# Normalising before the last layer in four groups, beside the outputs of the layer before

### What does this kernel compute?

```python
h = jnp.maximum(_layernorm(x, axis=-1), 0.0)
...
out = jnp.tanh(state @ o1_W.T + o1_b) @ o2_W.T + o2_b    # end of the gated layer
x = x + out
h = jnp.maximum(_layernorm(x, axis=-1), 0.0)
Q = (h @ WQ.T)
K = (h @ WK.T)
V = (h @ WV.T)
```

### What does the change do?

The output bias is added to x before the first step of the gated layer, so that an output tile takes one VectorE instruction in place of two. The normalisation runs as a `NodeStream`, in four groups of four tiles, inside the gated layer's block, between the outputs. The last layer's weights are loaded there too, once the gates are done, and split there; only a small bias value is still loaded in the last layer. The third chunk's outputs come behind the fourth chunk's hidden products on TensorE. The core of the diff:

```diff
@@ class NodeValues @@
-    def __init__(self, c, name, tmp, sp_at=AT_SP):
+    def __init__(self, c, name, tmp, sp_at=AT_SP, small=None):
...
@@ gated_layer @@
-    y = c.view(F + 50 * KB, [2, D], F32)
+    final = S.final = NodeStream(c, "n3", F, small=F + 60 * KB)
+    w32 = S.w32 = c.view(W, [3 * FT * D + 1], F32)
...
+    qkv = S.qkv = Split(c, "w4", w32, S.w_hi, S.w_lo)
...
+        sp.wait_ge(gate_done, GT * NC * STEPS)
+        for m, name in enumerate(("L3_WQT", "L3_WKT", "L3_WVT")):
+            sp.dma_start(w32[:, m * FT * D:(m + 1) * FT * D].rearrange("p (t f) -> p t f", f=D),
+                         dram[name].rearrange("(t p) f -> p t f", p=P)).then_inc(w_loaded, 16)
...
+        sp.wait_ge(w_loaded, 16 * 7)
@@ tensor @@
                 if t >= 2:
-                    pe.wait_ge(y_made, t - 1)
+                    pe.wait_ge(x_made, t - 1)
...
         output(0)
         output(1)
-        output(2)
         hidden(3, 0)
         hidden(3, 1)
+        output(2)
+        pe.wait_ge(t_made, FT * NC)
+        pe.wait_ge(gate_read, 3 + GT * NC * STEPS)
+        final.turns(pe, 0)
+        final.turns(pe, 1)
         output(3)
+        final.turns(pe, 2)
+        final.turns(pe, 3)
@@ vector @@
-                if t >= 2:
-                    dve.wait_ge(x_made, t - 1)
-                nc.vector.scalar_tensor_tensor(y[:, t % 2, :], c.psum[:, 2 + t % 2, 0:D], osplit.unscale, o2_bias,
-                                               ALU.mult, ALU.add).then_inc(y_made, 1)
-                dve.wait_ge(y_made, t + 1)
-                nc.vector.tensor_tensor(x[:, t, :], y[:, t % 2, :], x[:, t, :], ALU.add).then_inc(x_made, 1)
+                dve.wait_ge(biased, t + 1)
+                nc.vector.scalar_tensor_tensor(x[:, t, :], c.psum[:, 2 + t % 2, 0:D], osplit.unscale, x[:, t, :],
+                                               ALU.mult, ALU.add).then_inc(x_made, 1)
...
         low_parts(0, 0)
+        for t in range(NT):
+            nc.vector.tensor_tensor(x[:, t, :], x[:, t, :], o2_bias, ALU.add).then_inc(biased, 1)
...
+        final.begin(dve)
+
+        def split_parts():
+            dve.wait_ge(w_loaded, 16 * 7)
+            yield from qkv.vector_steps(dve)
+
+        parts = split_parts()
         output(0)
         hidden_low(2)
+        final.stats(dve, 0, x_made)
         output(1)
+        final.lows(dve, 0)
+        next(parts)
+        final.stats(dve, 1, x_made)
         output(2)
+        final.lows(dve, 1)
         hidden_low(3)
+        final.keeps(dve, 0, 1)
+        next(parts)
+        final.stats(dve, 2, x_made)
+        final.keeps(dve, 1, 1)
         output(3)
+        final.lows(dve, 2)
+        final.stats(dve, 3, x_made)
+        final.lows(dve, 3)
+        final.keeps(dve, 2, 1)
+        for _ in parts:
+            pass
+        final.keeps(dve, 3, 1)
@@ gpsimd @@
+        qkv.gpsimd(pool)
@@ scalar @@
         hidden_high(2)
+        final.deviation(act, 0)
+        final.highs(act, 0)
         hidden(3, 0)
         hidden(3, 1)
         hidden_high(3)
+        final.deviation(act, 1)
+        final.highs(act, 1)
+        final.keeps(act, 0, 0)
+        qkv.scalar(act)
+        final.deviation(act, 2)
+        final.highs(act, 2)
+        final.keeps(act, 1, 0)
+        final.deviation(act, 3)
+        final.highs(act, 3)
+        final.keeps(act, 2, 0)
+        final.keeps(act, 3, 0)
@@ hard_attention_layer @@
-    nodes = NodeValues(c, "n3", F + 32 * KB)
-    split = Split(c, "w4", w32, w_hi, w_lo)
+    nodes, split = S.final, S.qkv
...
-            nodes.tensor(pe)
-            split.ready(pe)
-            nodes.ready(pe)
...
-            nodes.vector(dve, prepare())
-
+            dve.wait_ge(w_loaded, 16)
...
-            split.gpsimd(pool)
...
-            nodes.scalar(act, split.scalar)
-            act.wait_ge(nodes.low, NT)
```

More of the change, by code:

```diff
@@ L146, in __init__ @@
         self.centred = c.view(tmp, [NT, D], F32)
-        small = tmp + 16 * KB
+        small = tmp + 16 * KB if small is None else small
         self.stats_of = c.view(small, [NT, 6], F32)
@@ L1385, in gated_layer @@
     o2_bias = c.view(F + 48 * KB + 256, [D], F32)
-    y = c.view(F + 50 * KB, [2, D], F32)
+    final = S.final = NodeStream(c, "n3", F, small=F + 60 * KB)
+    w32 = S.w32 = c.view(W, [3 * FT * D + 1], F32)
+    S.w_hi, S.w_lo = c.view(W + 7 * KB, [3 * FT * D + 1], F16), c.view(W + 11 * KB, [3 * FT * D + 1], F16)
+    qkv = S.qkv = Split(c, "w4", w32, S.w_hi, S.w_lo)
     sem = lambda n: c.sem("r_" + n)
+    biased, w_loaded = sem("biased"), sem("w_loaded")
     b_loaded = sem("b_loaded")
@@ L1396, in gated_layer @@
     sp_kept = [sem(f"sp_kept{j}") for j in range(NC)]
-    o_made, t_made, t_high, t_low, y_summed, y_made, x_made = (
-        sem(n) for n in ("o_made", "t_made", "t_high", "t_low", "y_summed", "y_made", "x_made"))
+    o_made, t_made, t_high, t_low, y_summed, x_made = (
+        sem(n) for n in ("o_made", "t_made", "t_high", "t_low", "y_summed", "x_made"))
     CB, GB, TB = 2 * FT, 4, 7
@@ L1416, in sync @@
                                  transpose=True).then_inc(sp_kept[j], 16)
+        sp.wait_ge(gate_done, GT * NC * STEPS)
+        for m, name in enumerate(("L3_WQT", "L3_WKT", "L3_WVT")):
+            sp.dma_start(w32[:, m * FT * D:(m + 1) * FT * D].rearrange("p (t f) -> p t f", f=D),
+                         dram[name].rearrange("(t p) f -> p t f", p=P)).then_inc(w_loaded, 16)
+        for g in range(4):
+            sp.dma_start(w32[HD * g:HD * (g + 1), 3 * FT * D:3 * FT * D + 1], dram["L3_we"]).then_inc(w_loaded, 16)
+        sp.wait_ge(w_loaded, 16 * 7)
     def tensor(pe):
@@ L1781, in hard_attention_layer @@
     values = c.view(AT_SP, [NT, H, 2, HD], F16)
-    w32 = c.view(W, [3 * FT * D + 1], F32)
-    w_hi, w_lo = c.view(W + 7 * KB, [3 * FT * D + 1], F16), c.view(W + 11 * KB, [3 * FT * D + 1], F16)
+    w32, w_hi, w_lo = S.w32, S.w_hi, S.w_lo
     wp = [v[:, 0:3 * FT * D].rearrange("p (m k n) -> p m k n", m=3, k=FT) for v in (w_hi, w_lo)]
@@ L1826, in _ @@
         def _(sp):
[L1827 to L1831, removed]
             sp.dma_start(be, dram["L3_be"].partition_broadcast(P)).then_inc(w_loaded, 16)
@@ L1945, in _ @@
             link = Chain(dve, chain)
-            def prepare():
-                dve.wait_ge(w_loaded, 16 * 8)
-                yield from split.vector_steps(dve)
-            nodes.vector(dve, prepare())
+            dve.wait_ge(w_loaded, 16)
             link(nc.vector.tensor_scalar(k_bias, w32[:, 3 * FT * D:3 * FT * D + 1], split.scale, STATE_SCALE * DOWN,
@@ L1958, in _ @@
             dve.sem_inc(consts, 1)
-            dve.wait_ge(split.low, 1)
             for n in range(4 * NC):
```

### What does the profiler show before the change?

One profiled execution on the slowest core, in us unless ns is written; L12 is line 12 of the kernel. 1 busy time (PEld: TensorE's weight loads), 2 busy tenths in 40 slices (PEclk: granted clock), 3 DMA queues, 4 the chain that ended last, 5 costly groups with the idle time before them and its releaser, 6 DMA issues. The chain is left out here.

```text
span 1937.5 us, 32801 instructions
## 1 busy us (share of the span) xinstructions
PE 1702.0 (88%) x13088; PEld 926.2 (48%) x13088; DVE 1137.3 (59%) x1911; ACT 807.2 (42%) x792; POOL 643.6 (33%) x388
## 2 busy tenths in 40 slices
PE   4899899698999999999999999999999486676665
PEld 3789895354444444444444444444444242333333
DVE  6789797567133423352333423351335769999998
ACT  4899892212111211121111211121113257888887
POOL 0000000000255925564555725590558001232321
PEclk9989999799999999999999999999999788999999
DMA  7611100110000100010001100100000045655555
GB/s 274 230 45 48 45 25 2 36 50 22 3 1 7 27 12 1 1 33 12 1 1 22 23 1 1 22 13 11 1 1 1 17 98 104 112 114 110 111 112 109
DMA packets 187029, 89.94 MB, mean 46 GB/s; under 512 B 173195, under 2 KB 181003, under 8 KB 183565
## 3 DMA queue, kind: packets, MB, share of 16 engines
q1 hardware_dynamic: 186900, 88.07, 18.6%
HBM read 36.06 MB, written 3.74 MB: 21 GB/s over the span
## 5 line engine op out<-in xcount | busy, mean ns | idle before, releaser
L1000 PE MATMUL psum<-arena 128*128 128x512 fp8e4 x2816 | 615.4, 380 | 8.1 <-DVE arena L1542 7.5
L1445 PE MATMUL psum<-arena 128*128 128x512 f16 x2160 | 469.9, 379 | 3.4 <-ACT arena L1667 3.4
L1000 PEld LDWEIGHTS psum<-arena 128*128 128x128 f16 x2816 | 275.8, 98 | 342.6 <-issue 14.2
L1643 POOL TENSOR_SCALAR arena<-arena,uv 128x512 f32<-128x512 f16 x120 | 214.6, 1789 | 460.4 <-DVE psum L1551 448.8
L1445 PEld LDWEIGHTS psum<-arena 128*128 128x128 f16 x2160 | 211.0, 98 | 259.2 <-issue 5.3
L2004 DVE CUSTOM_DVE_ANT_0 arena<-psum,arena 128x1024 f32<-128x1024 f32 x256 | 302.0, 1250 | 2.3 <-issue 2.2
L1542 DVE SCALAR_TENSOR_TENSOR arena<-psum,arena 128x512 f16<-128x512 f32 x80 | 55.2, 690 | 366.4 <-ACT arena L1658 366.4
L2090 ACT ACTIVATE arena<-arena 128x2048 fp8e4<-128x2048 f32 x128 | 249.1, 1993 | 45.3 <-DVE arena L2004 45.3
L1904 PE MATMUL psum<-arena 128*128 128x512 f16 x512 | 159.4, 395 | 103.3 <-DVE arena L2004 96.2
L1667 ACT ACTIVATE arena<-psum,arena,scales 128x512 f32<-128x512 f32 x120 | 92.9, 777 | 357.7 <-DVE psum L1551 357.7
L1551 DVE TENSOR_TENSOR psum<-psum,arena 128x512 f32<-128x512 f32 x120 | 83.1, 696 | 265.3 <-PE psum L1445 201.3
(11 more groups left out here) (196 smaller groups left out, 1541.2 us busy)
## 6 DMA issues: line engine op xcount, KB each, us to landing
arena<-in_adj_dram SPq DMA_DIRECT2D x16, 1024.0 KB, 5.2
arena<-s_rows_dram SPq DMA_DIRECT2D x8, 1024.0 KB, 4.8
arena<-arena SPq DMA_DIRECT2D x48, 128.0 KB, 2.3
arena<-arena SPq DMA_TRANSPOSE x192, 3.0
arena<-in_x_dram SPq DMA_DIRECT2D x4, 512.0 KB, 5.5
out_dram<-arena SPq DMA_DIRECT2D x16, 128.0 KB, 2.0
arena<-in_L_WgT_dram SPq DMA_DIRECT2D x1, 1536.0 KB, 16.4
raw_dram<-arena SPq DMA_DIRECT2D x1, 1536.0 KB, 10.7
```

Of the source, the lines that this page charges most:

```text
L1000: mm = nc.tensor.matmul(c.psum[:, bank, :], values[:, j, k * P:(k + 1) * P], moving[b // FT][:, j, chunk * CH:(chunk + 1) * CH], start=(j ...
L1445: mm = nc.tensor.matmul(bank, mp[b][:, k, g * P:(g + 1) * P], mov, start=(first and n == 1), stop=(last and n == total))
L1643: nc.gpsimd.tensor_scalar(share, deg_in[:, chunk], uv[:, g:g + 1], None, ALU.mult).then_inc(parts_made, 1)
```

### How long did it take before?

| | |
|---|---|
| time, median of 3 runs | 1942.29 us (1940.66 to 1943.22) |
| the profiled execution's own time | 1939.32 us |
| its span | 1937.5 us |
| PE busy | 1702.0 us (88%) |
| DVE busy | 1137.3 us (59%) |
| ACT busy | 807.2 us (42%) |
| POOL busy | 643.6 us (33%) |
| mean granted clock of TensorE, share of full speed | 0.965 |

### What happened to the run time?

The kernel needs nearly the same time, 0.23% more.

The changed kernel takes 1945.18 us (median of 15 runs, 1943.36 to 1946.72) against 1940.41 us for the kernel before on the same chips: 1.0023 times as long, 95% interval 1.0015 to 1.0031, which is 4.8 us more (2.9 to 6.0). The profiled execution took 1945.9 us, with a span of 1943.9 us; the one of before took 1939.32 us.

What follows compares the result with a forecast made beforehand. VectorE was taken to bound the stretch: 40 us without waits, plus 8, 4 and 6 us of waits, given as about 56 against 52.84 us. That meant 3.2 us more, 1945.5 us, range 1938.5 to 1950.

Steps and rivals of the forecast that it cites:

- VectorE bounds the stretch, and its work falls from 42.5 to about 37.6 us: First output copy to first projection matmul: VectorE busy 42.49 of 52.84 us, loses 6.9 us of adds, gains 2 us.
- The pause between the layers, 2.6 us, only moves: The 2.55 us pause between the two layers stays and only moves behind the normalisation.
- Output tiles three and four of each group cost some 2 us of waiting, 8 us in all: These tiles wait until the first two are read, then cost TensorE 1.2 us each at the low clock.
- The second group's copies, about 4 us: They wait for ScalarE's four high parts of the third group, and the last outputs wait for those transposes: about 4 us.
- After the last factor some 6 us beyond VectorE's own work: Nothing left to overlap: four high parts, eight transpose-and-copy turns and the weight split, some 6 us beyond VectorE's work.
- The sum, "about 56 us": Stretch from first output copy to first projection matmul: about 56 us against 52.84, so 3.2 us more.
- Outside this stretch little moves: Outside first output copy to first projection matmul: early adds beside long neighbour sums, weight loads during the last outputs.
- The early adds fall beside neighbour sums: Early bias adds fall beside long neighbour sums; sixteen adds of 0.43 us, 6.9 us, leave the stretch.
- The rival: TensorE keeps full clock across gaps, tiles about 0.6 us, handoffs hide, 6 us of waits: about 1936 us; chance faster 0.18.

### Why was the prediction right in its direction and time, and where it was off?

The forecast was 1945.5 us, 3.2 us more than before, by longer waits of VectorE in the stretch between the first output copy and the first projection matmul. The changed kernel took 1945.18 us, 4.8 us more than 1940.41 us for the kernel before on the same chips. The nearness of the time is partly luck: the forecast started from 1942.29 us, 1.9 us above what the larger number of runs gave.

**The main cause.** The normalisation in four groups makes VectorE wait for TensorE and ScalarE. With the four groups undone alone (two groups after all outputs, everything else of the change kept) the kernel took 1938.0 us against 1940.08 us before, so the groups cost 6.9 us (the 4.77 us lost with them and the 2.08 us gained without them), and the stretch fell from 57.07 to 50.21 us. Of the 6.9 us of stretch 5.2 are idle time of VectorE and 1.7 its own added work. Of the idle time 2.7 us are longer waits for transposed tiles, 1.4 us longer waits for output tiles, and 1.1 us small. What each of these two waits is worth in this order of work was measured by mending it alone. Both make the last four output tiles wait less, so the 5.3 and 5.0 us of stretch that they gained overlap:

- *Output tiles at TensorE's lower clock.* The groups open gaps in TensorE's work; after 4.74 us of idling two tiles took 2.74 us at a granted clock of 0.50, where two others took 1.47 us at 1.00, the upper of its two levels (2.4 GHz). In the kernel before the last ten of the sixteen tiles ran at 1.00. With 52 matmuls added that nothing reads, the stretch's mean granted clock rose from 0.65 to 0.83 of full speed, VectorE's waits for output tiles fell from 9.1 to 4.2 us, and the kernel took 1940.06 us, as long as before (1940.08). The Trainium skill (TensorE: Matmul & The Clock Gate, Part 1: The HAM clock gate) says that TensorE runs at half rate unless recent activity has released its clock; the trace agrees, with 1.4 us a tile against 0.7 us (2.74/2 and 1.47/2).
- *The second group's late copies.* ScalarE made the high part of the weight split and the third group's high parts (which need that group's statistics from VectorE) before it copied the second group's transposed tiles, and the last chunk's outputs stood behind those tiles on TensorE. VectorE idled for 3.08 us in one piece. With these copies put ahead on ScalarE and VectorE, the stretch was 5.0 us shorter and the kernel took 1942.38 us against 1940.08 us before.

With the copies put ahead and 32 of the 52 added matmuls together, the stretch was 49.53 us and the kernel took 1937.44 us against 1940.2 us before: the four groups are then no longer behind the two (50.21 us and 1938.0 us).

**Point by point.**

- *VectorE bounds the stretch, and its work falls from 42.5 to about 37.6 us* (42.5 less 6.9 of adds, plus 2 of extra chains): 37.94 us measured. Right as an amount of work; that less of it also means less time did not hold (last point).
- *The pause between the layers, 2.6 us, only moves*: 2.97 us from the last copy to the first projection matmul. Right.
- *Output tiles three and four of each group cost some 2 us of waiting, 8 us in all*: 9.1 us. Right in size, and the reason, the low clock, holds: with the clock raised by added matmuls 4.2 us are left. In the first three chunks it is 1.9 to 2.0 us each, on tiles three and four; in the last one all four tiles wait, 3.2 us, because the second group's copies made them late.
- *The second group's copies, about 4 us*: 3.08 us in one wait, and 2.1 us fewer of these waits when mended. Right in kind, a little too large, and TensorE's wait is longer than four high parts: 6.55 us, as those parts themselves wait for statistics.
- *After the last factor some 6 us beyond VectorE's own work*: this term was mis-sized. From the end of the last factor (1560.80) to the last copy (1567.94) are 7.14 us, with VectorE busy for 4.93 of them: 2.2 us. The low parts, copies and the rest of the weight split, VectorE's own work, filled most of the time between the transposes.
- *The sum, "about 56 us"*: the terms as written, 40 + 8 + 4 + 6, make 58; the stretch took 57.07 us. The forecast was taken 2 us lower than its own terms; with 58 it would have been 1947.5 us, so this slip helped the time by luck. Measured, the listed terms make 55.3 us (37.94 of work, 2.97 of pause, 9.1, 3.08 and 2.2), and 1.8 us are small waits that were not listed.
- *"Outside this stretch little moves"*: not quite. In the profiled pair 1.35 us more went in the four gated steps, and 0.67 us because the last layer loads its one constant when ScalarE already needs it (3.50 against 2.83 us from the first projection matmul to ScalarE's first copy of a projection). The medians leave only 0.5 us outside the stretch (4.77 - 4.23), and the code ahead of it differs by more than these 2 us among the profiled executions.
- *The early adds fall beside neighbour sums*: they do, 5.45 us of VectorE with TensorE at work. But what they were to save was worth little: with the early adds alone VectorE worked 5.8 us less in the stretch, which became 0.2 us shorter, and the kernel took 1941.09 us against 1940.08 (ratio 0.9996 to 1.0015). VectorE's waits for output tiles rose from 1.5 to 6.6 us.

The rival, that TensorE keeps its clock and some 6 us of waits remain, was a true mechanism and not what this order of work gave: in the kernel as changed the output tiles behind the gaps ran at a granted clock of 0.50 to 0.52.

### What carries over to other kernels?

Interleaving a stage into another pays only if the order of each engine lets the next one start: write down for every handoff which instruction stands ahead of it on the engine that must serve it, since here one copy on ScalarE behind a weight split and four high parts of another group held up TensorE for 6.55 us and VectorE for 3.08. Taking work off the engine that bounds a stage gives little where its partner's pace comes next: with sixteen adds moved away, 5.8 us less work was worth 0.2 us, in part because the last four output tiles then took 1.4 us more at a lower granted clock. And gaps in TensorE's work can cost twice, once as idle time and once as slower matmuls after it: 52 added matmuls that nothing reads took away the whole 4.8 us of loss. The mean granted clock of a stretch does not show this: it was 0.66 before and 0.65 after, and only the rows of single tiles tell.

### What did the runs show of the hardware?

A near tie between VectorE and GpSimd falls one way before and the other way after. Timeline of the last chunk of one gated step before and after (the same instructions: L1646 is L1686, L1565 is L1583):

```profile
868.54 1.56 POOL L1646 TENSOR_SCALAR arena<-arena,uv 128x512 f32<-128x512 f16 x1
868.63 1.14 DVE L1565 SCALAR_TENSOR_TENSOR arena<-arena 128x512 f32<-128x512 f32 x1 [0.19 <-ACT arena L1667]
```

```profile
868.35 1.45 DVE L1583 SCALAR_TENSOR_TENSOR arena<-arena 128x512 f32<-128x512 f32 x2 [0.25 <-ACT arena L1708]
869.14 2.64 POOL L1686 TENSOR_SCALAR arena<-arena,uv 128x512 f32<-128x512 f16 x1
```

Before, GpSimd's instruction starts 0.09 us ahead of VectorE's second one and takes 1.56 us, while VectorE's takes 1.14 us in place of 0.69; after, VectorE's pair is ahead and GpSimd's instruction takes 2.64 us. From the start of VectorE's pair to the end of GpSimd's chain it is 3.75 us before and 4.77 us after. In the same steps TensorE waits 0.17 to 0.24 us for the state's transposes, and not before; that the one makes the other is read from the order of the rows and was not tried. The Trainium skill (GPSIMD Engine Reference, 1. Specifications) says that GpSimd shares its interfaces to on-chip memory with VectorE, and that it contends with VectorE's instructions that have two inputs there; L1583 is one of these, and the durations agree: 1.14 against 0.69 us, and 2.64 against 1.56 us. Why the tie falls the other way in the kernels with early adds, every time in six profiles and never in two of the kernel before, was not tried.

TensorE's clock was not told by its last gap alone: after 2.72 us of idling each, the last four output tiles took 3.09 us in the kernel before and 4.46 us with the early adds alone, though matmuls had run up to that gap in both. The granted clock was 1.00 and 0.62 in these four tiles. What made the difference stays open.
